# x1 made directly behind the output product; norm statistics and second shift moved in VectorE's order

**Trace summary.** The page is one execution under the profiler, slowest core; times in us unless marked ns, Lnnn a source line. Parts: engine busy times, 40 slices in busy tenths (PEclk is TensorE's granted clock), DMA queues, the critical chain, the costliest instruction groups (busy, mean ns, idle before and its releaser), DMA issues.

```text
span 1210.4 us, 19252 instructions
## 1 busy us (share of the span) xinstructions
PE 1113.9 (92%) x7158; PEld 1000.6 (83%) x7158; DVE 623.3 (51%) x1519; ACT 563.1 (47%) x901; POOL 618.4 (51%) x661
## 2 busy tenths in 40 slices
PE   7999899989899439999999999999999999999995
PEld 5878787878788428999999999999999999999995
DVE  6677767776677424434434533543443444443332
ACT  4665566556655125444434434534433543443340
POOL 1034443344335553374574674664755755755745
PEclk9988999999889559999999999999999999999998
DMA  8997566556765442332432432332432332322312
GB/s 298 345 314 156 130 182 147 133 142 177 176 150 146 109 159 65 131 118 73 148 106 85 145 105 87 131 121 89 138 111 80 129 130 81 103 87 83 101 57 70
DMA packets 55581, 161.53 MB, mean 133 GB/s; under 512 B 11317, under 2 KB 19976, under 8 KB 53440
## 3 DMA queue, kind: packets, MB, share of 16 engines
q0 software_dynamic: 29184, 83.40, 25.1%
q1 hardware_dynamic: 26304, 76.91, 19.1%
HBM read 101.61 MB, written 67.83 MB: 140 GB/s over the span
## 4 chain that ended last, share of the span: by engine, by line
PE 62%; DMA 0%; DVE 0%; issue 0%; ACT 0%; POOL 0%; POOLq 0%
PE ps_y L1230 10%; PE ps_y L1232 10%; PE ps_y L1231 10%; PE ps_h L1216 10%; PE ps_h L1218 10%; PE ps_h L1217 10%; PE ps_x L1202 2%; DMA xin<-expert_in 0%; DVE xT_lo L1254 0%; ACT xT_hi L1159 0%; POOL out_dram L1129 0%; DVE y L1280 0%; DVE y L1287 0%; POOLq L1129 0%
## 5 line engine op out<-in xcount | busy, mean ns | idle before, releaser
L1269 DVE TENSOR_TENSOR g_lo<-g,g_hi 128x1024 fp32r<-128x1024 f32 x128 | 157.0, 1226 | 409.7 <-ACT g_hi L1178 409.7
L1174 ACT ACTIVATE g<-ps_h 128x1024 f32<-128x1024 f32 x128 | 131.5, 1027 | 413.4 <-PE ps_h L1218 413.4
L1230 PE MATMUL ps_y<-w_hi,g_hi 128*128 128x256 f32 x1024 | 291.6, 285 | 0.7 <-issue 0.7
L1232 PE MATMUL ps_y<-w_hi,g_lo 128*128 128x256 f32 x1024 | 288.5, 282 | 0.0
L1231 PE MATMUL ps_y<-w_lo,g_hi 128*128 128x256 f32 x1024 | 287.9, 281 | 0.0
L1129 POOL DMA_INDIRECT out_dram<-y,ids x128 | 136.5, 1066 | 207.5 <-DVE y L1287 173.7
L339 POOL DMA_INDIRECT expert_in<-h,row x128 | 128.1, 1001 | 196.1 <-DVE h L916 134.7
L1216 PE MATMUL ps_h<-xT_hi,w_hi 128*128 128x512 f32 x512 | 203.3, 397 | 2.5 <-DVE xT_lo L1254 2.5
L1218 PE MATMUL ps_h<-xT_hi,w_lo 128*128 128x512 f32 x512 | 203.0, 396 | 0.0
L1217 PE MATMUL ps_h<-xT_lo,w_hi 128*128 128x512 f32 x512 | 202.4, 395 | 0.0
L1230 PEld LDWEIGHTS ps_y<-w_hi,g_hi 128*128 128x128 f32 x1024 | 192.8, 188 | 4.9 <-issue 0.8
(11 more groups left out here) (174 smaller groups left out, 1748.7 us busy)
## 6 DMA issues: line engine op xcount, KB each, us to landing
expert_in<-zeros SPq DMA_DIRECT2D x16, 1040.0 KB, 16.2
xin<-expert_in SPq DMA_DIRECT2D x32, 520.0 KB, 3.7
w_raw<-in_L_ffn_w SPq DMA_DIRECT2D x16, 1024.0 KB, 5.9
xt<-in_L_attn_x SPq DMA_DIRECT2D x16, 512.0 KB, 5.4
xt<-gates_dram POOLq DMA_DIRECT2D x16, 512.0 KB, 9.7
out_dram<-x SPq DMA_DIRECT2D x16, 512.0 KB, 3.6
out_dram<-gates_dram POOLq DMA_DIRECT2D x16, 512.0 KB, 7.7
gates<-gates_dram SPq DMA_DIRECT2D x16, 384.0 KB, 6.7
```

The costliest lines, as they stand in the source:

```text
L1174: act.activation(g[:, q % 2], ps_h[:, q % 2], ACT.Gelu_apprx_tanh).then_inc(g_ready, 1)
L1230: pe.matmul(to, g_hi[:, par, f, rows], w2_hi[:, w, f], start=(f == 0), stop=False)
L1232: last = pe.matmul(to, g_lo[:, par, f, rows], w2_hi[:, w, f], start=False, stop=(f == FC - 1))
L1269: dve.tensor_tensor(g_lo[:, m % 2, 2 * q:2 * q + 2], g[:, q % 2], g_hi[:, m % 2, 2 * q:2 * q + 2].bitcast(F32), ALU.subtract).then_inc(glo ...
```

**Timings so far.**

| | before |
|---|---|
| median of the runs | 1212.31 us |
| the profiled execution's own time | 1212.11 us |
| its span in the profile | 1210.4 us |
| mean granted TensorE clock | 0.95 |
| TensorE busy | 1113.9 us, 92% |
| VectorE busy | 623.3 us, 51% |
| ScalarE busy | 563.1 us, 47% |
| GpSimd busy | 618.4 us, 51% |
| TensorE busy, mean granted clock, 220 to 250 us | 24.50 of 30 us, 0.89 |
| TensorE busy, mean granted clock, 250 to 280 us | 27.17 of 30 us, 0.94 |
| TensorE busy, mean granted clock, 460 to 490 us | 30.00 of 30 us, 1.00 |

**Computes.**

```python
h = layernorm(x) * (1 + ca) + sa
q, k, v = split(h @ Wqkv + bqkv)                  # 16 x 512 x 256 each
q, k = q / norm(q), k / norm(k)
kv = sum(k * v, over the tokens of the batch)
x1 = x + ga * ((q * kv) @ Wout + bout)
h = layernorm(x1) * (1 + cb) + sb
scores = softmax(h @ router_w)                    # top 2 of 8 experts
y = sum over k of weight[k] * (gelu(xe @ w1[e]) @ w2[e])   # tokens within capacity
out = x1 + gb * (y + bias)
```

**Modification.** It reorders VectorE's and ScalarE's lists. No operation is added or taken away. On VectorE `attended` comes directly behind the weights of the shares and `scaled`; the statistics and the mean of the first norm of batch n + 3 go ahead of the first and of the second key-value product (for the first two batches, whose statistics run before the loop has filled, both behind the first product and the low half of h), and its shift ahead of the fourth; `shifted` goes behind the second norm's mean; the low half of the output weights moves from the end of a step to the next step, ahead of the key-value products; `sums_out` and `gated_weights` go last. On ScalarE `deviation1` goes between the third key tile and the third tile of the second norm, and the high half of the output weights goes last, behind the query parts.

```diff
--- before.py
+++ after.py
@@ -492,10 +492,9 @@
                 last.then_inc(s["qsq_ready"], 1)
 
             pipeline(act, [(modulated, 2), (k_tile(0), 1), (norm2(0), -1), (k_tile(1), 1), (norm2(1), -1),
-                           (k_tile(2), 1), (norm2(2), -1), (k_tile(3), 1), (norm2(3), -1), (k_length, 1),
-                           (second_modulated, 1),
-                           (share_parts, -1), (q_length, 0), (deviation1, 3), (norm1, 3), (x1_turned, 0),
-                           (out_weights, 1), (deviation2, 0), (q_parts, 1)])
+                           (k_tile(2), 1), (deviation1, 3), (norm2(2), -1), (k_tile(3), 1), (norm2(3), -1), (k_length, 1),
+                           (second_modulated, 1), (share_parts, -1), (q_length, 0), (norm1, 3), (x1_turned, 0),
+                           (deviation2, 0), (q_parts, 1), (out_weights, 1)])
 
         @block.tensor
         def _(pe):
@@ -785,6 +784,14 @@
                         last.then_inc(s["st1_ready"], 1)
                 return stats
 
+            def first_stats(m, i, par):
+                if m < 2:
+                    norm1_stats(range(J))(m, i, par)
+
+            def later_stats(m, i, par):
+                if m >= 2:
+                    norm1_stats(range(J))(m, i, par)
+
             def norm1_mean(m, i, par):
                 dve.wait_ge(s["st1_ready"], m + 1)
                 after(dve, "nmr1_ready", m)
@@ -1022,14 +1029,13 @@
                                          choice_base[:, :, :].rearrange("p j k -> p (j k)"),
                                          ALU.min, ALU.add).then_inc(s["row_ready"], 1)
 
-            pipeline(dve, [(logits_out, -1), (best, -1), (best_no, -1), (chosen_out, -1), (marks, -1), (kv_tile(0), 1),
-                           (h_rest, 2), (kv_tile(1), 1), (q_rest(0), 0), (kv_tile(2), 1), (q_rest(1), 0),
-                           (kv_tile(3), 1), (second_rest, 1), (router_parts, 1), (router_rows, 0), (ranks_out, -1), (own_ranks, -1), (rank_sums, -1), (row_parts, -1),
+            pipeline(dve, [(logits_out, -1), (best, -1), (best_no, -1), (chosen_out, -1), (marks, -1), (gated_rest, 0),
+                           (later_stats, 3), (kv_tile(0), 1), (h_rest, 2), (first_stats, 3), (norm1_mean, 3), (kv_tile(1), 1), (q_rest(0), 0), (kv_tile(2), 1), (q_rest(1), 0),
+                           (norm1_shift, 3), (kv_tile(3), 1), (second_rest, 1), (router_parts, 1), (router_rows, 0),
+                           (ranks_out, -1), (own_ranks, -1), (rank_sums, -1), (row_parts, -1),
                            (row_sums, -1), (rows_out, -1), (share_sums, -1), (first_weight, -1), (second_weight, -1),
-                           (scaled, -1), (shifted, -1),
-                           (norm1_stats((0, 1, 2, 3)), 3), (norm1_mean, 3), (norm1_shift, 3),
-                           (attended, 0), (norm2_stats, 0), (norm2_mean, 0), (sums_out, 1), (gated_weights, 1),
-                           (norm2_shift, 0), (logit_rest, 0), (gated_rest, 1)],
+                           (scaled, -1), (attended, 0), (norm2_stats, 0), (norm2_mean, 0), (shifted, -1),
+                           (norm2_shift, 0), (logit_rest, 0), (sums_out, 1), (gated_weights, 1)],
                      (-2, setup), (-1, rest_of_setup))
 
 
```

**Outcome.** Change in run time: -2.5%.

The changed kernel takes 1182.35 us (median of 4 runs, 1180.58 to 1182.89), against 1212.74 us before (4 runs, 1211.1 to 1214.13). The ratio is 0.9747, with a 95% interval from 0.973 to 0.9764: 30.4 us faster. The predicted time was 1175 us.

A forecast was written before the change was run, and what follows sets the result against it. TensorE was taken to set the pace, stopping once per batch for VectorE; about 3 us per batch over 13 to 14 batches, some 41 us, less 4 for early loads, gave 37 us, so 1175 us, range 1160 to 1192 us.

The forecast's parts named there:

- the gain of a batch: Attention half, per batch: 2.7 plus 1.5 minus 0.8, less a little for clock that doesn't return, about 3 us.
- Idle time: TensorE's 3.02 us wait per batch ahead of the turning of x1 shrinks to about 0.3 us.
- The clock: Transposes of x1 and first query matmuls lose about 1.5 us per batch to lower clock; most should return.
- New waits in the key-value tiles: Statistics and low-half output weights ahead of the first key-value product add 0.8 us of TensorE waits per batch.
- The sum over the batches: About 3 us per batch over 13 to 14 batches of the attention half, some 41 us gained.
- The early loads: Batches 4 and 5 want input some 10 us sooner, while zero stores fill the queues: 3 to 5 us once.
- The start and the end: First and last steps of the attention half: the sum held no loss there besides 4 us for early loads.
- GpSimd's later scatters "had slack": In the attention half, GpSimd's scatters begin later but had slack; no cost was put on them.
- The way in which the time could have ended on the other side: Late first product stalls key-value tiles two to four over 4 us per batch, clock drops, loads stall start: about 1220 us; slower 0.03.

**Why the prediction was right on the gain of a batch, and short on the start, one load and the end.**

The main cause of the 30.4 us is that TensorE no longer stands idle for the making of x1, once in nearly every batch, nor runs at the lower clock behind that idle time. VectorE had put the first norm's statistics, mean and shift, 2.7 us with a wait of 0.6 for ScalarE in them, between the end of the output product and x1. With these three stages alone moved, the kernel took 1180.36 us; with them alone put back into the changed kernel, 1211.28 us, against 1182.35 changed and 1212.74 before. The other moves of the change, called its companions here (the second shift behind x1, the low half of the output weights in the next step, the query parts ahead of the output weights on ScalarE), are not needed for the gain.

**Idle time, forecast to shrink by 2.7 us per batch: right.** From the start of the key-value sums to the turning of x1 it was 4.68 us before and 1.98 us after, 2.70 less.

**The clock, forecast to give back 1.5 us per batch: right, and slightly large.** From the turning of x1 to the router product it was 5.06 us before and is 3.72 us after, 1.34 less. The granted clock in the steady stretch rose from 0.93 to 1.00. How far this term is tied to all of the idle time going was not foreseen: with the three stages put back and the second shift left behind x1, the idle time was 1.57 us in place of 2.8 to 3.0, and the low clock behind it lost 1.23 us more than before, so the period stayed at 23.82 us (23.86 before). The Trainium skill, TensorE: Matmul & The Clock Gate, section "What's actually happening", has a clock of two levels, 1.2 and 2.4 GHz, where activity releases the throttle; the trace of the kernel with the stages put back agrees, with granted clocks of 0.50 and 1.00 in neighbouring stretches of 3.3 and 3.7 us, and matmuls of 512 columns 0.42 and 0.23 us apart in them.

**New waits in the key-value tiles, forecast at 0.8 us per batch: right.** Turning of the normed x to ranks takes 8.20 us, against 7.42, 0.78 more. Most of it comes with the companions, which put the low half of the output weights, 0.69 us of work, ahead of the first product: with the three stages moved alone this stretch takes 7.60 us and the steady period is 20.0 us, not 20.61. The statistics by themselves add some 0.2 us; that the low half makes up the rest was not tested by itself.

**The sum over the batches, forecast at 41 us: a little small.** The 15 periods, without the excess of the one long one, are 43.8 us shorter. The 13 to 14 batches fit (43.8 over the 3.25 us of a steady period is 13.5); the small term is the gain of a batch, where 2.7 plus 1.5 minus 0.8 was cut to 3 us for clock that would not return, and 3.25 us was measured.

**The early loads, forecast at 3 to 5 us once: the right mechanism, too small.** It is 7.64 us, all between the x1 of the second and of the third batch (28.25 against 20.61 us). VectorE's statistics now stand ahead of the key-value product that TensorE waits for. For batch 5 they wait 6.1 us for an input whose load was issued at 80.34 us, behind five zero stores of 1.04 MB, and the first products behind the wait run at the lower clock. The forecast took the load's landing, 10.7 us in the trace before, as a fixed figure; it was 14.0 us for this load. The excess is that of one profile: with the three stages moved alone, and the same stores, this period is 30.78 us; with them put back it is 22.80 and VectorE waits for no input. With the zero stores split over two batches the kernel took 1177.76 us; with all of them one batch later the wait moved to the next load and doubled, 12.86 us, and the kernel took 1187.04 us. The Trainium skill, DMA: Bandwidth & Descriptors, section "Two DMAs through the same engine are not ordered", says that within one queue of one DMA engine the descriptors start in order; the traces agree, as the wait goes wherever the zero stores stand ahead of a load in SyncE's queue.

**The start and the end, put at nothing in the sum: this is the step that failed.** The gain of a batch was multiplied out and only the loads were taken off. The first x1 comes at 57.65 us against 52.23, and the first expert product 45.64 us after the last x1 against 44.06: 5.4 and 1.6 us lost. At the start, the statistics of the third batch stand ahead of the very first key-value product, for which TensorE's tiles wait 3.35 us instead of 2.04, with low clock behind. The cause is the move of the three stages: with them moved alone the first x1 came at 57.46 us, with them alone put back at 52.87. With the third batch's statistics behind that product the wait was 2.05 us and the first x1 came at 54.76. The size is less certain: two kernels with the same work up to there made it at 55.22 and 57.72 us, so some 2.5 us may be scatter between executions. At the end, the last but one scatter waits for the second shift, which is now behind x1. GpSimd begins it at 375.65 us, 5.5 us behind the last x1, and ends it some 10 us later, and the last scatter starts 17.5 us after the last x1, against 16.1 before, where it waited for VectorE and not for GpSimd's own work. The forecast that GpSimd's later scatters "had slack" failed in the last two steps. Here the companions are the cause: from the last x1 to the first expert product it is 44.1 us before and 44.2 with the three stages moved alone, and 46.1 with the companions alone, where the last scatter too starts 17.5 us after the last x1. That it is the second shift, and not another companion, is read from GpSimd's order and was not run by itself.

Together: 43.8 gained, less 7.6, 5.4 and 1.6, with 0.4 us from the experts' half, is the 29.5 us between the two profiled spans. The forecast's 37 us is too large by the start and the end (7.0) and by the size of the early load (3.6), and 2.8 of that was made up by the larger sum over the batches. The way in which the time could have ended on the other side, key-value tiles stalling by over 4 us per batch, did not come.

**What to carry to other kernels.**

When the bounding engine waits once per iteration for a helper engine, look at what the helper does between the release and the answer, and move what the answer does not need; count the clock lost behind the idle time as well, and aim to remove all of it, since with about half of it gone the steady period here stayed as long as before. Then walk through the first iterations, the last ones and the loads separately: work that is done earlier meets its inputs earlier, and here that took back 14.6 of 43.8 us. If a change has companions, run its main part alone: here it gave the whole gain.

**What the runs showed of the hardware that was not expected.**

- A shorter idle time was followed by a longer stretch at the lower clock: behind 3.02 us idle the matmuls ran slow for about 3 us from the turning on, behind 1.57 us for 5.6 us, and the period was the same (23.86 and 23.82 us).
- The clock also fell with hardly any idle time. With only the three stages moved, two steady periods took 21.7 and 21.8 us instead of 20.0; in one of them the transposes of x1 at 169.96 took 1.92 us, with no idle time in their row, and the granted clock of 169 to 193 us was 0.93. What sets these periods apart was not found.
- The kernel with the stages put back spread over 16.6 us in 10 runs (1197.35 to 1213.95), where the changed one spread over 2.3 us in 4. The time went with the mean granted clock: 0.952 in the fastest execution, 0.944 in one of 1204.3 us, 0.935 to 0.938 in those over 1210 us. What lets the clock fall less in some executions was not tested.
